# GpSimd's t blocks begun one tile sooner, and the lows of t1 placed on both sides of an a low

### Which function is being tuned?

```python
# layer 0: ids = itok_B_4_50, one adapter for each sequence
Bx  = einsum('bni,bri->bnr', x, B[ids])
x   = x + einsum('bnr,bor->bno', Bx, A[ids])
# layer 1: language = itok_B_0_7
base   = einsum('btd,od->bto', x, W)
logits = einsum('btd,ed->bte', x, Wr) + 5.0 * one_hot(language, 8)
topw, topi = top_k(logits, 2)
gates  = sum(one_hot(topi, 8) * softmax(topw)[..., None], axis=-2)
h      = einsum('btd,erd->bter', x, A1)
x      = x + base + 2.0 * einsum('bter,bte,eor->bto', h, gates, B1)
```

### Which lines change?

GpSimd makes chunk 0 of t1, t2 and t4 ahead of the a low of tile 3, and every later chunk one tile sooner; half of t3 moves from tile 7 into tile 6. Four of t's lows are spread over tiles 3, 5 and 6 and behind them the other five come in one piece, ahead of the a low of tile 8. The a low of tile 9 now waits until the gates of tile 7 are made. ScalarE's splits of t2 and of the second half of t3 move one tile sooner. In the first pair two lows of t1 come behind the low of S2, and two behind the a low of the pair's next tile; before, all four stood behind the low of S4 and ahead of that a low.

```diff
--- before.py
+++ after.py
@@ -530,39 +530,42 @@
                 nc.gpsimd.tensor_tensor(t_w[:, k, 1, c, :], t_raw[:, k, 1, c, :],
                                         t_w[:, k, 0, c, :].bitcast(F32), ALU.subtract).then_inc(t_lo, 1)
 
+            pool.wait_ge(w_lo_dve, len(LO_DVE))
+            pool.wait_ge(w_lo_act, len(LO_ACT))
+            t_chunk(0)
+            pool.wait_ge(t_step, 7)
             for m in range(3, 3 + CB):
                 a_lo_part(m, m + 1, max(m, 4))
                 pool.wait_ge(a_lo_ready, m + 1)
                 reload_b(m + 2)
                 if m > 3:
                     reload_a(m + 1)
-                else:
-                    pool.wait_ge(w_lo_dve, len(LO_DVE))
-                    pool.wait_ge(w_lo_act, len(LO_ACT))
-                t_chunk(m - 3)
-                pool.wait_ge(t_step, 7 * (m - 2))
+                if m - 2 < CB:
+                    t_chunk(m - 2)
+                    pool.wait_ge(t_step, 7 * (m - 1))
+                else:
+                    for c in range(T3_DVE, CB):
+                        t3_chunk(c)
+                    pool.wait_ge(t3_pool, 3 * (CB - T3_DVE))
+                if m != 4:
+                    t_low(*{3: (1, 0), 5: (1, 1), 6: (2, 0)}[m])
+                    pool.wait_ge(t_lo, {3: 1, 5: 2, 6: 3}[m])
             a_lo_part(K - 1, K, K - 1)
             pool.wait_ge(a_lo_ready, K)
             reload_b(K + 1)
             reload_a(K)
             reload_a(K + 1)
-            for c in range(T3_DVE, CB):
-                t3_chunk(c)
-            t_low(1, 0)
-            t_low(1, 1)
-            pool.wait_ge(t_lo, 2)
-            pool.wait_ge(t3_pool, 3 * (CB - T3_DVE))
+            for c in range(2, CB):
+                t_low(1, c)
+            for c in range(1, CB):
+                t_low(2, c)
+            pool.wait_ge(t_lo, 2 * CB)
             a_lo_part(K, K + 1, K + 1)
             pool.wait_ge(a_lo_ready, K + 1)
             reload_b(K + 2)
-            t_low(1, 2)
-            t_low(1, 3)
-            t_low(2, 0)
-            pool.wait_ge(t_lo, 5)
+            pool.wait_ge(gate_step, GATE * K)
             a_lo_part(K + 1, K + 2, K + 1)
             pool.wait_ge(a_lo_ready, K + 2)
-            for c in range(1, CB):
-                t_low(2, c)
             reload_b(K + 3)
             reload_a(K + 2)
 
@@ -570,6 +573,11 @@
                 pool.wait_ge(ss_hi, 4 * q + which)
                 nc.gpsimd.tensor_tensor(xs[:, slot, 1, :, :], raw, xs[:, slot, 0, :, :].bitcast(F32),
                                         ALU.subtract).then_inc(ss_lo, 1)
+
+            def t1_low(c):
+                pool.wait_ge(f_hi, CB + c + 1)
+                nc.gpsimd.tensor_tensor(t_w[:, 0, 1, c, :], t_raw[:, 0, 1, c, :],
+                                        t_w[:, 0, 0, c, :].bitcast(F32), ALU.subtract).then_inc(f_lo, 1)
 
             def a_lo_paired(m, last_b, last_a):
                 pool.wait_ge(a_hi_ready, m + 1)
@@ -588,21 +596,22 @@
                 more = b + 2 < T
                 s_lo(q, S3, s3_slot(q), xt[:, 0, chunks(0), :])
                 s_lo(q, S2, s2_slot(q), xt[:, 1, chunks(1), :])
+                if q == 0:
+                    t1_low(0)
+                    t1_low(1)
+                    pool.wait_ge(f_lo, 2)
                 if more:
                     reload_a(b + 2)
                 pool.wait_ge(gate_step, GATE * (a + 1))
                 s_lo(q, S1, s1_slot(q), xt[:, 1, chunks(0), :])
                 s_lo(q, S4, s4_slot(q), s4[:, :, :])
-                if q == 0:
-                    for c in range(CB):
-                        pool.wait_ge(f_hi, CB + c + 1)
-                        nc.gpsimd.tensor_tensor(t_w[:, 0, 1, c, :], t_raw[:, 0, 1, c, :],
-                                                t_w[:, 0, 0, c, :].bitcast(F32), ALU.subtract).then_inc(f_lo, 1)
                 if more:
                     pool.wait_ge(ss_lo, 4 * q + S4)
+                    a_lo_paired(a + 2, b + 2, b + 2)
                     if q == 0:
+                        t1_low(2)
+                        t1_low(3)
                         pool.wait_ge(f_lo, CB)
-                    a_lo_paired(a + 2, b + 2, b + 2)
                     if b + 4 < T:
                         reload_b(a + 4)
                         reload_b(b + 4)
@@ -1182,18 +1191,18 @@
                 exp_part(n)
                 if n + 1 < K:
                     x1_hi_part(n + 1)
-                if 3 <= n < 3 + CB:
-                    t2_split(n - 3)
+                if 2 <= n < 2 + CB:
+                    t2_split(n - 2)
                 if n in (3, 5):
                     t3_split((n - 3) // 2)
                 for m in turned(n)[1:] if n == 1 else turned(n):
                     xt_part(m)
                 if n == K - 2:
+                    for c in range(T3_DVE, CB):
+                        t3_split(c)
                     put_part(K)
                 if n == K - 1:
                     split_a(K)
-                    for c in range(T3_DVE, CB):
-                        t3_split(c)
                     put_part(K + 1)
                     for c in range(CB):
                         t_last_split(c)
```

### Where does the old version spend its time?

One profiled execution on the slowest core, in us unless ns is written; L12 is line 12 of the kernel. 1 busy time (PEld: TensorE's weight loads), 2 busy tenths in 40 slices (PEclk: granted clock), 3 DMA queues, 4 the chain that ended last, 5 costly groups with the idle time before them and its releaser, 6 DMA issues.

```text
span 521.5 us, 9815 instructions
## 1 busy us (share of the span) xinstructions
PE 500.6 (96%) x3356; PEld 462.6 (89%) x3356; DVE 394.6 (76%) x914; ACT 278.2 (53%) x617; POOL 285.1 (55%) x253
## 2 busy tenths in 40 slices
PE   6799999999958989999999999999999999999997
PEld 6588999898948979999999999999999999999996
DVE  5779699695885958878696878778696878778622
ACT  4645433544434656564747565564747565564731
POOL 5442368888964765556373644546473644455220
PEclk9799999999996999999999999999999999999999
DMA  8932524443322224435333344435324344431201
GB/s 331 332 106 82 133 52 131 132 112 111 102 73 87 69 77 130 136 121 139 119 89 99 123 102 142 121 123 137 126 85 100 121 102 145 120 121 41 83 24 58
DMA packets 31159, 60.45 MB, mean 116 GB/s; under 512 B 4349, under 2 KB 20477, under 8 KB 31109
## 3 DMA queue, kind: packets, MB, share of 16 engines
q1 hardware_dynamic: 24432, 38.81, 23.8%
q0 software_dynamic: 6656, 20.98, 14.6%
q10 hardware_dynamic: 20, 0.03, 0.0%
HBM read 43.02 MB, written 16.78 MB: 115 GB/s over the span
## 4 chain that ended last, share of the span: by engine, by line
PE 61%; ACT 1%; issue 1%; POOL 1%; DVE 1%; DVEq 0%; ACTq 0%; POOLq 0%
PE x_bank L784 21%; PE o_bank L784 15%; PE o_bank L775 13%; PE o_bank L751 4%; PE x_bank L657 3%; PE x_bank L751 3%; PE b_bank L633 2%; PE b_bank L618 1%; POOL a_t L582 0%; ACT bx_pair L983 0%; POOL t_w L599 0%; DVE xs L1245 0%; ACT a_t L956 0%; ACT x_bank L1004 0%; ACT xs L1024 0%
## 5 line engine op out<-in xcount | busy, mean ns | idle before, releaser
L738 PE MATMUL o_bank<-w_hi,xs 128*128 128x324 f32 (+1 forms) x336 | 92.0, 348 | 0.0
L582 POOL TENSOR_TENSOR a_t<-a_raw,a_t 64x1024 fp32r<-64x1024 f32 x22 | 52.7, 2395 | 64.5 <-ACT a_t L956 61.2
L571 POOL TENSOR_TENSOR xs<-xt,xs 128x512 fp32r<-128x512 f32 x36 | 46.7, 1297 | 64.6 <-ACT xs L1046 55.5
L775 PE MATMUL o_bank<-w_hi,xs 128*128 128x264 f32 x384 | 75.2, 287 | 0.0
L413 POOL DMA_INDIRECT a_near<-in_L_cond_A_dram,a_run x58 | 55.2, 952 | 31.3 <-DVE a_raw L1382 15.8
L738 PEld LDWEIGHTS o_bank<-w_hi,xs 128*128 128x128 f32 x336 | 61.1, 193 | 5.5 <-issue 1.0
L784 PE MATMUL x_bank<-t_w,xs 128*128 128x448 f32 x288 | 63.9, 370 | 0.0
L1382 DVE STREAM_TRANSPOSE a_raw<-a_near 128x1024 f32<-128x1024 f32 x29 | 58.6, 2022 | 5.6 <-POOL a_t L582 3.1
L775 PEld LDWEIGHTS o_bank<-w_hi,xs 128*128 128x128 f32 x384 | 61.4, 189 | 0.9
L784 PE MATMUL o_bank<-w_hi,xs 128*128 128x448 f32 x192 | 59.5, 370 | 0.0
L784 PE MATMUL x_bank<-w_hi,xs 128*128 128x448 f32 x192 | 59.3, 370 | 0.0
(11 more groups left out here) (166 smaller groups left out, 1161.6 us busy)
## 6 DMA issues: line engine op xcount, KB each, us to landing
out_dram<-out_sb SPq DMA_DIRECT2D x30, 512.0 KB, 2.9
x_near<-in_x_dram SPq DMA_DIRECT2D x104, 128.0 KB
w_in<-in_L_cond_W_dram SPq DMA_DIRECT2D x6, 512.0 KB, 13.2
x_far<-in_x_dram SPq DMA_DIRECT2D x16, 128.0 KB
x_near<-in_x_dram SPq DMA_DIRECT2D x2, 512.0 KB
out_sb<-in_L_cond_W_dram SPq DMA_DIRECT2D x2, 512.0 KB, 14.4
a_near<-in_L_cond_A_dram,a_run POOLq DMA_INDIRECT x58
out_dram<-out_sb SPq DMA_DIRECT2D x4, 224.0 KB, 2.1
```

Of the source, the lines that this page charges most:

```text
L571: nc.gpsimd.tensor_tensor(xs[:, slot, 1, :, :], raw, xs[:, slot, 0, :, :].bitcast(F32), ALU.subtract).then_inc(ss_lo, 1)
L582: nc.gpsimd.tensor_tensor(lower, a_raw[Q:P, :], lower.bitcast(F32), ALU.subtract)\
L738: mm = pe.matmul(O[part][:, 0:hi - lo], x1_at(n, c // CB, low)[:, c % CB, :], w[:, c, lo:hi], start=(k == 0), stop=(k == K3 - 1), skip_gro ...
L775: mm = pe.matmul(O[0][:, 0:hi - lo], xs[:, raw_slot(j, c // CB), low, c % CB, :], w[:, c, lo:hi], start=(k == 0), stop=(k == K3 - 1), skip ...
```

### How fast was the old version?

| what | value |
|---|---|
| time, median of 3 runs | 523.97 us (522.82 to 524.15) |
| profiled execution | 523.29 us, span 521.5 us |
| TensorE busy | 500.6 us, 96% of the span |
| VectorE (DVE) busy | 394.6 us, 76% |
| ScalarE (ACT) busy | 278.2 us, 53% |
| GpSimd (POOL) busy | 285.1 us, 55% |
| mean granted TensorE clock | 0.984 of full speed |

### Faster or slower?

The edit saved 2.4% of the run time.

The kernel after takes 511.39 us (median of 4 runs, 508.65 to 511.85), the kernel before in the same job 523.5 us. The ratio is 0.9758, 95% interval 0.972 to 0.9795: 2.4% faster. The forecast was 511.5 us with a range of 509.5 to 514.5.

A forecast was written before the change was run, and what follows sets the result against it. The prediction took TensorE, busy for 96% of the span, to set the time. Gains of 8.4 (gate wait), 2.6 (half clock) and 1.5 us (first pair) sum to 12.5, taking 523.97 to 511.5 us, range 509.5 to 514.5.

The forecast's parts named there:

- without a gap: Before tile 7's gates: VectorE's small SBUF copies and sums run slow exactly while GpSimd works through t's lows uninterrupted.
- about 10: VectorE's string from 140.3 to 158.9 us: about 10 us of stretching counted, more than TensorE's wait.
- 2.6 us on TensorE's half clock: After tile 7's gate turn: without the wait, full clock gives back about 2.6 us more.
- the rows at 0.50 and 0.89: Clock rows around tile 7: TensorE at half clock from 159 to 164 us, not fully back until 168.
- the first chunk fit into tile 1: GpSimd's idle time in tile 1: the first t chunk's 8.5 us fit between its last A load and next a low.
- The lows of t were to end 0.7 us before VectorE's string: Ahead of tile 7's gates: t's lows end near 139.6 us, before VectorE's string, counted from 140.3 us.
- The gates of tile 7 were to be ready 0.3 us ahead of TensorE: Tile 7's gate turn: gates ready at about 150.2 us, TensorE comes at 150.5, so 8.4 us go.
- not quite idle before the gates: The forecast had GpSimd idle between the a low of tile 8 and the gates of tile 7.
- The term that was too small: First pair: splitting t1's four lows around the a low removes TensorE's 1.4 us wait; 1.5 us in the sum.
- perhaps 0.2 more: First pair: a possible extra gain of 0.2 us beyond the 1.4 us wait.
- about 3 us of the forecast: First pair: with two of t1's lows moved behind it, the a low starts about 3 us sooner.
- 8.4, 2.6 and 1.5: Forecast gains: tile 7's gate wait 8.4 us, half clock behind it 2.6, first pair 1.5; sum 12.5 us.

### Why was the prediction right, and which term was too small?

The main cause. In the kernel before, GpSimd's lows of t and its lows of the adapter matrices (the a lows) of tiles 8 and 9 ran just when VectorE worked through its small SBUF instructions on the way to the gates of tile 7. Those instructions ran slow (bx_t took 2.50 us beside 0.35, a weight product 1.87 beside 0.16), the gates came late, and TensorE stood still for 8.38 us. With the t blocks one tile sooner and the a low of tile 9 behind the gates, the stretch from the first-layer products of tile 8 to the gate turn of tile 7 fell from 12.96 to 4.48 us, 8.48 us of the 12.95 that the whole span from the first gate turn on lost.

What the forecast had wrong here is which of GpSimd's work did the holding. It laid the slow instructions to the lows of t, made "without a gap". GpSimd and VectorE in the kernel before:

```profile
143.19 2.39 POOL L445 TENSOR_TENSOR a_t<-a_raw,a_t 64x1024 fp32r<-64x1024 f32 x1
...
146.87 3.48 POOL L530 TENSOR_TENSOR t_w<-t_raw,t_w 128x448 fp32r<-128x448 f32 x3
...
148.21 1.13 DVE L1412 TENSOR_TENSOR bx_own<-bx_all,own 128x128 f32<-128x128 f32 x1
...
150.47 0.35 DVE L1417 SCALAR_TENSOR_TENSOR bx_t<-bx_hi,minus_odd,bx_own 128x128 fp32r<-128x128 f32 x1
...
153.92 2.34 POOL L445 TENSOR_TENSOR a_t<-a_raw,a_t 64x1024 fp32r<-64x1024 f32 x1 [3.57 <-ACT a_t L956]
```

The two slowest instructions ran beside the a lows: bx_t (143.24 to 145.74 us) beside that of tile 8, the weight product (154.40 to 156.27) beside that of tile 9. And there was a gap: from 150.35 to 153.92 us GpSimd did nothing, and the bx_t of tile 9 took its 0.35 us. Against the durations in the kernel after, VectorE's string was stretched by 9.8 us (the forecast's "about 10"), of which 3.9 lie beside the two a lows and the rest beside the lows of t and the sum ahead of them. Both causes went with the change. The bx instructions of tile 8 now end at 142.50 us, just ahead of the a low of tile 8 at 142.62, and the a low of tile 9 waits for the gates. No run moves the a low of tile 9 alone, or the t blocks without it, so how the 8.48 us divide between the two is not shown.

That it was stretching and not lateness is shown by two runs. Eight needless sums on GpSimd, put into the quiet stretch of the kernel after, brought back durations of 1.12 to 1.29 us, a wait of 4.12 us and 5.3 us of time (a single run), though nothing on the way to the gates waits for them. And in the kernel before, with only the last six lows and the a low of tile 9 moved behind the gates, TensorE's wait fell from 8.4 to 2.8 us with no semaphore of GpSimd coming sooner. The rest of that wait belongs to the lows and the a low that still ran over tile 8's bx instructions, where bx_t again took 2.50 us.

Memsets in place of the sums left the instructions with two SBUF inputs at 0.29 and 0.35 us and the time at 511.19 us (a single run, beside 511.39 for the kernel after). The Trainium skill, page "SBUF — State Buffer", section "Who interferes with whom", says that a VectorE instruction with two SBUF inputs contends with a GpSimd instruction that reads SBUF, and not with one that only writes it; the runs agree, with 1.20 and 1.26 us under the sums and 0.29 and 0.35 under the memsets for the same two instructions. The same page and section of the Trainium skill also have copies, casts and tensor-by-scalar instructions contend when they use VectorE's second pair of ports; the 0.76 us of a cast and 0.83 us of a gate product under the memsets agree with that, if that is the mode they ran in, which no run here shows; another cast kept its 0.23 us under the memsets.

The clock. The forecast put 2.6 us on TensorE's half clock behind the idle time, from the rows at 0.50 and 0.89 (5 us and 4 us long; by themselves they give 2.9). The stretch from the gate turn to the first-layer products of tile 9 went from 7.79 to 5.10 us, 2.69 us, with the granted clock at 1.00 throughout. That this came so near the forecast is partly luck: with the split of t1's lows alone in the kernel before, TensorE waited 8.49 us at the same place, and the same stretch took 6.68 us, only 1.58 more than the 5.10 at full clock. The Trainium skill, page "TensorE: Matmul & The Clock Gate", section "What's actually happening", names 1.2 GHz as the rate after idling and 2.4 GHz as the full one; the trace agrees, with 0.50 granted behind the 8.38 us of idleness and 1.00 once it was gone.

Nothing lost elsewhere. The forecast had the first chunk fit into tile 1. It did: the a low of tile 3 began at 63.66 us, against 62.52 before, of which 0.95 is the later set-up, and from the gate turn of tile 0 to the middle of tile 7 TensorE took 0.18 us more. The lows of t were to end 0.7 us before VectorE's string of small instructions; they ended 0.08 us before it (141.14 and 141.22 us), which was just enough. The gates of tile 7 were to be ready 0.3 us ahead of TensorE; they were 0.5 us ahead. GpSimd was not quite idle before the gates, as the forecast had it: one B load of 0.96 us runs there, and it stretched nothing.

The term that was too small is the first pair: 1.5 us, the 1.4 us wait and "perhaps 0.2 more". The two stretches of the first pair gave 1.67 and 0.41 us, 2.08 together. The direction and the place were right: with the t blocks moved alone the 1.4 us wait came back and these stretches measured 31.36 us, as before, against 29.28; with t1 split alone they measured 29.30, and the kernel gained 0.48% (ratio 0.9952, 0.9932 to 0.9971). What was left out of the term is mostly at the pair's end: TensorE's last first-layer products there ran in two pieces with a wait of 0.19 us between them before (197.69 to 199.11 us), and in one piece of 1.01 us after. That is the whole 0.41 us, since from their end to the next landmark both kernels take 10.19 us. The a low of tile 10 began 2.41 us behind the first gate turn of the pair (170.31 - 167.90), where it had begun 5.96 us behind it (183.90 - 177.94), 3.55 us sooner, about the 3 us of the forecast. VectorE's transpose of A, which had stood 3.12 us for that a low, began 5.22 us behind the same turn instead of 8.44, and the bx_t behind it was ready at 11.34 instead of 14.02, ahead of TensorE's products at 12.51.

The total was close since the terms were: 8.4, 2.6 and 1.5 against 8.48, 2.69 and 2.08, less 0.30 us in stretches that were taken as unchanged, which makes 12.95. The set-up of the profiled run after was 0.95 us longer, and that leaves the 12.0 us by which the two profiled runs differ. That the median of 511.39 lies within 0.2 us of the forecast is luck in part, as the set-up alone moves by more than that from run to run.

### What carries over to other kernels?

When a late engine's small instructions last several times their usual time, look at what the engine beside it does in the same microseconds before looking for a late semaphore: GpSimd work off the critical path can sit on it by way of VectorE. Look at each slow instruction by itself, since it may not be the largest group of GpSimd's work that lies beside it. Put GpSimd's long sums where VectorE transposes or reads PSUM (in the kernel after the transpose of A took 2.05 us beside the lows of t, and bx_half, with one input in PSUM, 0.29 beside an a low), and keep them away from its chains of small SBUF instructions. Move them earlier into idle time rather than later: work that was put off held the next stage here and gave back 5.9 of the 8.3 us that it had gained. And price an idle gap of TensorE with the half clock behind it: 8.4 us of waiting cost 11.2 us here, and 8.5 us cost 10.2 in another run.

### What did the runs show of the hardware that was not expected?

- The size of a VectorE instruction does not protect it: a product of 128x1 that takes 0.16 us took 1.87 us beside GpSimd's a low of tile 9, and 0.92 us beside the eight needless sums. The chain from bx_all to bx_t, 1.3 us when undisturbed (145.11 to 146.38), took 5.0 us beside those sums (144.67 to 149.64).
- The holding works in both directions. In the kernel before with its last six lows of t put behind the gates, the six lows that ran beside VectorE's four w_lo subtractions took 8.25 us, 1.37 each, where the five lows of the kernel after took 5.61, 1.12 each; the subtractions took 5.78 us instead of 2.23.
- Memsets held a cast of 128x2 for 0.76 us but left the cast bx_hi of 128x128 at 0.23 us in the same stretch. Whether the second fell between two memsets was not tried.
- A wait of 2.8 us at the gate turn of tile 7 in that same kernel left the granted clock at 1.00 from 150 to 160 us, around it and behind it; a wait of 4.1 us with the eight needless sums, and one of 4.2 us in the first pair of that same kernel, were followed by a mean granted clock of 0.66 (155 to 160 us, and 170 to 175 us).
- The cost of the half clock behind a wait is not fixed by the wait's length: behind 8.38 us of it TensorE lost 2.69 us, behind 8.49 us only 1.58, both against the 5.10 us of the same stretch at full clock.
